# Two attention layers on one core: the place of a pair's copy, and extra products beside the last pair

## The diff under test

The copy of a pair's sums is issued after the fourth exponential of the next pair's first step, instead of after the second exponential of its second step. In the wide steps without maxima, each score product but those of the last step is followed by a 62-row bf16 product of 512 columns into MX[:, 1], which nothing reads. The tiles of the last projection, and two of the banks of the pair sums, trade the halves of MX, since the wide scores use MX[:, 0]. The loop over the three tiles at the end is written out; its order stays tile 0, the last values, tiles 1 and 2.

```diff
-        last_bank = [XB[:, :], MX[:, 0, 0:HALF], MX[:, 0, HALF:]]
-        pair_bank = [ST[:, 0, :], ST[:, 1, :], MX[:, 1, 0:HALF], MX[:, 1, HALF:], PV[:, :], *last_bank]
+        last_bank = [XB[:, :], MX[:, 1, HALF:], MX[:, 1, 0:HALF]]
+        pair_bank = [ST[:, 0, :], ST[:, 1, :], MX[:, 0, 0:HALF], MX[:, 0, HALF:], PV[:, :], *last_bank]
...
+            def keep_busy(p, s, j):
+
+                hh = j // 2
+                rows = slice(HEAD_ROWS * hh, HEAD_ROWS * hh + SHIFT_ROW)
+                nc.tensor.matmul(MX[:, 1, hh * HALF:(hh + 1) * HALF], STQ[rows, p % BUFS, s * 128:(s + 1) * 128],
+                                 STK[rows, p % BUFS, 0:HALF], start=True, stop=True)
...
                         if rows:
                             maxima(*rows[0], j // 2, j % 2)
+                        elif wide(p, s) and (p, s) < (ALL_PAIRS - 1, TILES - 1):
+                            keep_busy(p, s, j)
...
-            for n in range(3):
+            tile("z", 1, 0, last_bank[0]).then_inc(z_ready, 1)
+            for part in range(2):
+                values(ALL_PAIRS - 1, TILES - 1, part)
+            for n in (1, 2):
                 tile("z", 1, n, last_bank[n]).then_inc(z_ready, 1)
-                if n == 0:
-                    for part in range(2):
-                        values(ALL_PAIRS - 1, TILES - 1, part)
...
-                        if s == 1 and j == 1 and p > 0:
+                        if s == 0 and j == 3 and p > 0:
                             copy_out(p - 1)
```

## The program it belongs to

```
x = x + attn(layernorm(x))      # per head: softmax(q k^T / sqrt(8)) v, then Wo and bo
x = x + ffn(layernorm(x)):
    q = (q / |q| + query_embedding) * softplus(temperature)
    h = softmax(q k^T / sqrt(8)) v                    # per head, heads joined to 128 columns
    g = softmax(h Wr^T + br), all but the 3 largest set to 0, times 3
    w = softmax(h Ws^T + bs)                          # two columns
    out = (h * (2*w0*w0 + 2*w1*sum(g))) Wp^T + bp
```

## Where the time went without the edit

| what | before |
|---|---|
| time, median of 2 runs (range) | 811.22 us (805.59 to 816.86) |
| the profiled execution: its own time, its span | 819.37 us, 817.6 us |
| granted TensorE clock over the span | 0.958 of full |
| TensorE busy | 715.5 us (88%) |
| VectorE busy | 681.6 us (83%) |
| ScalarE busy | 607.8 us (74%) |
| chain that ended last, by engine | PE 64%, ACT 17%, DVE 11%, issue 6% |
| L466, scores to ST: busy, instructions | 348.1 us, 1002 |
| L417, score products for the maxima | 349.5 us, 1024 |
| L481, value products | 337.1 us, 4096 |
| L623, exponentials from ST: busy, mean of one | 544.5 us, 595 ns |
| L638, copies of PV: busy, instructions, mean | 18.9 us, 32, 592 ns |

### Its profile

One profiled execution on the slowest core, in us unless ns is written; L12 is line 12 of the kernel. 1 busy time (PEld: TensorE's weight loads), 2 busy tenths in 40 slices (PEclk: granted clock), 3 DMA queues, 4 the chain that ended last, 5 costly groups with the idle time before them and its releaser, 6 DMA issues.

```text
span 817.6 us, 15936 instructions
## 1 busy us (share of the span) xinstructions
PE 715.5 (88%) x6460; PEld 220.0 (27%) x6460; DVE 681.6 (83%) x800; ACT 607.8 (74%) x1128; POOL 140.7 (17%) x115
## 2 busy tenths in 40 slices
PE   4479889999999989999999888999999999999993
PEld 2122222222222323322222223322222222222222
DVE  4888889998999977899999877999989998997346
ACT  4447768887888777688888677788878888887650
POOL 3473000000001228450001137460000100000000
PEclk9699999999999999999999999999999999999857
DMA  3514000000002000050001100040001100000010
GB/s 95 178 31 159 24 25 24 24 25 24 25 24 74 11 23 25 24 179 22 24 23 57 33 24 24 21 172 22 19 19 54 53 25 24 25 25 6 25 51 26
DMA packets 22061, 36.20 MB, mean 44 GB/s; under 512 B 5192, under 2 KB 9320, under 8 KB 21988
## 3 DMA queue, kind: packets, MB, share of 16 engines
q1 hardware_dynamic: 18068, 22.14, 9.0%
q0 software_dynamic: 3920, 13.04, 4.8%
HBM read 18.60 MB, written 16.11 MB: 42 GB/s over the span
## 4 chain that ended last, share of the span: by engine, by line
PE 64%; ACT 17%; DVE 11%; issue 6%; POOL 2%; DVEq 0%; POOLq 0%; ACTq 0%
PE ST L466 28%; PE PV L481 27%; ACT PT L623 15%; DVE NM L750 6%; ACT E L638 2%; PE MX L417 1%; PE XB L531 1%; PE MX L466 1%; DVE stats L824 1%; PE MX L531 1%; PE XB L453 1%; PE ST L528 1%; POOL ONN L1077 1%; PE XB L549 1%; PE XB L536 1%
## 5 line engine op out<-in xcount | busy, mean ns | idle before, releaser
L750 DVE TENSOR_REDUCE NM<-MX 128x1 f32<-128x1024 f32 x512 | 604.2, 1218 | 82.6 <-PE MX L417 68.6
L623 ACT ACTIVATE PT<-ST 128x512 f32<-128x512 f32 x1002 | 544.5, 595 | 152.0 <-PE ST L466 144.2
L481 PE MATMUL PV<-PT,VA 128*32 128x256 f32 x4096 | 337.1, 402 | 46.0 <-ACT E L638 46.0
L417 PE MATMUL MX<-STK,STQ 62*128 62x512 bf16 x1024 | 349.5, 392 | 15.8 <-DVE NM L750 9.6
L466 PE MATMUL ST<-STQ,STK 64*128 64x512 bf16 x1002 | 348.1, 391 | 11.1 <-ACT PT L623 1.1
L466 PEld LDWEIGHTS ST<-STQ,STK 64*128 64x128 bf16 x1002 | 86.7, 93 | 299.7 <-ACT PT L623 245.6
L481 PEld LDWEIGHTS PV<-PT,VA 128*32 128x32 f32 x4096 | 82.6, 109 | 192.2 <-issue 134.9
L417 PEld LDWEIGHTS MX<-STK,STQ 62*128 62x128 bf16 x1024 | 86.7, 93 | 29.3 <-DVE NM L750 22.0
L1064 POOL DMA_DIRECT2D ON<-head_sums x6 | 3.3, 552 | 326.8 <-DMA head_sums<-E 178.5
L1033 POOL TENSOR_TENSOR RN<-N,half_neg 128x64 f32<-128x64 f32 x4 | 42.3, 10564 | 34.2 <-ACT N L671 34.2
L638 ACT COPY E<-PV 128x512 f32<-128x512 f32 x32 | 18.9, 592 | 4.0 <-PE PV L481 4.0
(11 more groups left out here) (138 smaller groups left out, 281.1 us busy)
## 6 DMA issues: line engine op xcount, KB each, us to landing
STQ<-q_parts SPq DMA_DIRECT2D x62, 96.0 KB
STK<-k_parts SPq DMA_DIRECT2D x62, 96.0 KB
q_parts<-QB POOLq DMA_DIRECT2D x9, 256.0 KB, 2.9
q_parts<-QB POOLq DMA_DIRECT2D x3, 768.0 KB, 4.8
k_parts<-KB POOLq DMA_DIRECT2D x9, 256.0 KB, 3.2
k_parts<-KB POOLq DMA_DIRECT2D x3, 768.0 KB, 4.9
head_sums<-E SPq DMA_DIRECT2D x124, 18.0 KB
STQ<-NB SPq DMA_DIRECT2D x128, 2.0 KB
```

What stands on the lines that cost most here:

```text
L417: done = nc.tensor.matmul(MX[:, hh, here], STQ[rows, pm % BUFS, qt * 128:(qt + 1) * 128], STK[rows, pm % BUFS, here], start=True, stop=True)
L481: last = nc.tensor.matmul(PV[32 * g:32 * g + 32, cols], VA[:, p // PAIRS, v:v + 32], PT[:, s % 2, j, cols], start=(s == 0 and part == 0), ...
L623: nc.scalar.activation(PT[:, s % 2, j, :], score_bank(p, s, j), ACT.Exp)\
L750: nc.vector.tensor_reduce(NM[:, pm % 2, c:c + 1], MX[:, hh, :], AX.X, ALU.max, negate=True)\
```

## Expected

The prediction took TensorE, busy for 88% of the span, to bound the kernel. From 811.2 us it took 37.5 us for earlier copies and 6 us net at the end, giving 768 us, from 752 to 787.

## On the chip

Change in run time: -5.2%.

| | before | after |
|---|---|---|
| time, median (range, runs) | 816.88 us (805.21 to 819.67, 10) | 769.28 us (766.62 to 771.41, 11) |
| ratio, 95% interval | | 0.9475 (0.9428 to 0.9522) |
| the profiled execution: its own time, its span | 819.37, 817.6 us | 769.16, 767.3 us |
| granted TensorE clock over the span | 0.958 | 0.976 |
| TensorE, VectorE, ScalarE busy | 88%, 83%, 74% | 92%, 90%, 79% |

The times of the kernel before lie in two groups, here three runs near 805 us and seven from 816 to 820 us, so its median depends on how many fall into each, and the ratio, which is of means, leaves out the three longest; the profiled execution is one of the longer. The changed kernel has one group.

A forecast was written before the change was run, and what follows sets the result against it.

The forecast's parts named there:

- Step one: At 31 pair boundaries: the copy of finished sums starts 1.21 us earlier, saving 37.5 us; some 0.3 us of each wait stays.
- Step two: At the end, after the last boundary: a shorter stop and denser work hold the clock, 6 us net after extra products.
- The rival: Wait moves to scores needing delayed exponentials, clock falls, extra products cost 23 us: 834 us; chance of slower 0.02.

## Review

### Why the prediction was right, and where a term was off

**What made the kernel faster** is that TensorE no longer stands still where one pair of heads follows another. Its next value products begin the accumulator anew and must wait until ScalarE has copied the finished sums out, and that copy stood two exponentials too far back in ScalarE's order. TensorE's wait for the copies went from 46.0 to 6.3 us, and a pair beside which nothing else is prepared from 21.20 to 20.05 us. With the copy put back and the extra products kept, the kernel took 804.80 us; with the copy early and no products 768.53 us, as good as the 769.28 us of the whole change. So the copy's place is worth 36.3 us. With the copy one exponential later than in the change it was 787.56 us, which lies between, as a wait that follows the copy's start must.

**The forecast of 768 us, from 752 to 787,** held: 769.28 us, a ratio of 0.9475 (0.9428 to 0.9522), where 768 of 811.2 is 0.947.

**Step one, that the copy would start 1.21 us earlier at each of 31 boundaries, for 37.5 us in all,** held: 36.3, or 1.17 a boundary. It was right to price how much earlier the copy starts, and not the whole 46.0 us of wait. The forecast that some 0.3 us of each stop stays was right too (0.26 in the timeline), and so was that the two exponentials behind the copy, which it delays, are nearly hidden. Two pairs beside which the next layer is prepared seem to gain nothing, as 28.53 us became 28.47; but in the changed kernel the clock fell for a short time inside them (0.94 over the pair), and with the early copy at a clock of 1.00 one of them took 27.19 us.

**Step two, a net gain of 6 us at the end, was mis-sized, and its reason was half right.** "A shorter stop and denser work should hold the clock" names two means where either is enough for the last pair. What the runs showed, the clock being that of one profiled execution each:

| stop at the last boundary | extra products | last pair, granted clock | times |
|---|---|---|---|
| 1.5 us | no (the kernel before) | 31.15 us, 0.51 | two groups, near 805 and 818 us |
| 1.5 us | yes | 17.77 us, 1.00 | 804.80 us (10 runs) |
| 0.4 us | no | 17.73 us, 1.00 | 768.53 us (4 runs) |
| 0.4 us | yes (the change) | 17.76 us, 1.00 | 769.28 us (11 runs) |

Against the profiled execution of the kernel before, the last pair gave 13.4 us, twice the net 6. Against its shorter times the end gave about nothing: the eight short runs on the chip of the 768.53 us have a median of 804.4 us, which is 35.9 us more, and the copies alone are worth 36.3. So the 6 us lies near the mean of two outcomes, neither of which it describes. Its working does not give 6 us either: half of 40 products of 0.34 us is 6.8 us, not 4, and the 10 us counted for the clock less 6.8 is 3.

With one long stop alone put back, at the last boundary, and no products, the last pair took 30.71 us at 0.52, and the kernel 784.73 us (on another chip) instead of 768.53. So it is a stop of 1.5 us amid thin work (four scores and eight value products a step, and no maxima) that leaves the last pair at the low clock. The thin work without that stop did not, and the stop with the products beside the scores did not in any of ten runs, by their times. The stop can still bring the clock down where the work is dense: behind 3 of the other 30 stops of the kernel before (2 in its second profile), where maxima run beside the scores, it fell too, but was at 1.00 again within 5 us, with 1.3 to 1.5 us lost each time. What the thin work does at least, then, is that the clock does not come back. Whether it also makes the fall likelier is not shown.

Since the early copy takes the stop away, the 40 products add nothing in this change. The forecast priced them at up to 0.34 us each. They cost nothing: a product uses the rows of the array that its score leaves free and starts with it (743.18 beside 743.17), and the last pair is as long with them as without. The Trainium skill, in "TensorE: Matmul & The Clock Gate", Part 3, Packing small matmuls, says that matmuls in different row groups run at the same time, with starts about 4 ns apart; the trace agrees, with starts within 0.01 us.

**The base was a mixture, and that the total came so close is in part luck.** The sum started from 811.2 us, the mean of one run near 806 and one near 817. Against the group near 805 us the change gains about 36 us, nearly all of it the copies; against the group near 818, to which both profiles of the kernel before belong, about 49, with the low clock of the last pair on top. The forecast total of 43.5 lies between, and against the later median of 816.88 the gain is 47.6.

**The rival,** that the copy would only move the wait on to the scores that need the delayed exponentials, and that the extra products would cost 23 us at a falling clock, did not come about: a pair beside which nothing else is prepared shortened by 1.15 us, and the clock of the last pair held.

### What to carry to other kernels

Where engines hand an accumulator on, place the copy that frees it by when its input is complete, not by a convenient spot in the copying engine's order: each instruction ahead of it was paid on the busiest engine at every hand-over, here with some 0.6 us. Before filling an engine with work to hold its clock, take away the stop behind which the clock falls; here that made the filling needless. And where the times of a kernel lie in two groups, find which stretch differs before pricing a change there.

### What the runs showed of the hardware

A stop of TensorE of 1.5 us at the last boundary was followed by a clock of 0.50 (1.2 GHz) for some 30 us where the work on both sides was four 64-row scores and eight value products a step, even though the engine showed busy for 3.00 of 3.00 us in each full window behind it. Behind the same stop with the 62-row products beside the scores, and behind a stop of 0.4 us without them, it stayed at 1.00. Behind the same stop with maxima beside the scores it stayed at 1.00 at 27 boundaries of 30 (28 in the second profile of that kernel), and at the others it fell to 0.50 and was back within 5 us. The kernel before fell into its upper group in 19 of 34 runs, so the same stop and work do not always end the same way; what decides it within one kernel stays open.
